# Attention by both parts of V in one pass, with the second film products and the norms of row group 0 moved

### What does this kernel compute?

```python
h = film(rmsnorm(x, norm1_w), cond, film1_w, film1_b)       # x * (1 + scale) + shift
Q, K, V = h @ q_w + q_b, h @ k_w + k_b, h @ v_w + v_b
attn = softmax(einsum('bnd,bmd->bnm', Q, K) * D ** (-0.5))
x = x + (einsum('bnm,bmd->bnd', attn, V) @ proj_w + proj_b)
h = film(rmsnorm(x, norm2_w), cond, film2_w, film2_b)
return x + gelu(h @ mlp_w1 + mlp_b1) @ mlp_w2 + mlp_b2      # hidden width 1024
```

### What was edited?

Attention takes the high part of the probabilities with both parts of V as one moving operand of 512 columns, which fills a whole bank with two halves; the low part still meets only the high part of V. A tile has 8 matmuls of 512 columns and 8 of 256 in place of 24 of 256. VectorE adds both halves to the rows, one after the other, with a wait between. The second film products go to other tiles (two before the tiles, two in tile 0, one each in tiles 1, 2, 5 and 6), and GpSimd norms the rows of group 0 in its tiles 7 and 8.

```diff
+                if t in (7, 8):
+                    pool.wait_ge(coef_ready, 2 * B)
+                    normed_rows(GROUPS, range(2 * t - 14, 2 * t - 12))
...
+                dve.scalar_tensor_tensor(out=x_rows[:, t, :], in0=bank(6 + t % 2)[:, D:2 * D], scalar=row_inv[:, col],
+                                         in1=x_rows[:, t, :], op0=ALU.mult, op1=ALU.add).then_inc(low_attended, 1)
+                dve.wait_ge(low_attended, t + 1)
                 dve.scalar_tensor_tensor(out=x_rows[:, t, :], in0=bank(6 + t % 2, D), scalar=row_inv[:, col],
                                          in1=x_rows[:, t, :], op0=ALU.mult, op1=ALU.add).then_inc(rows_done, 1)
...
+            second_film(0, 2)
             for t in range(TILES):
...
                 if t == 0:
+                    second_film(2, 4)
                     turn_blocks(0)
                 if t in (1, 2):
                     low_V(GROUPS - 1, range(2 * t - 2, 2 * t))
+                    second_film(3 + t, 4 + t)
...
-                if LAG <= t < LAG + 2 * DT * B:
-                    b, k = divmod(t - LAG, 2 * DT)
...
-                    film_products(1, b, lambda n: h_full[:, 0, 0:D], (k,))
-                    if k == 2 * DT - 1:
-                        coefficients(1, b)
-                if t in (TILES - 5, TILES - 4):
-                    normed_rows(GROUPS, 0, range(2) if t == TILES - 5 else range(2, GT))
+                if t in (LAG + 1, LAG + 2):
+                    second_film(2 * DT + t - LAG + 1, 2 * DT + t - LAG + 2)
...
-                n = 0
                 for k in range(KT):
-                    for a, s in PASSES:
-                        last = pe.matmul(bank(6 + t % 2, D), probsT[:, t % 2, a, k, :], V_all[:, t // KT * KT + k, s, :],
-                                         start=(n == 0), stop=(n == KT * len(PASSES) - 1))
-                        n += 1
+                    hi, lo = (probsT[:, t % 2, a, k, :] for a in (HI, LO))
+                    keys = V_all[:, t // KT * KT + k, :, :]
+                    both = keys.rearrange("p a n -> p (a n)")
+                    if k == 0:
+                        pe.matmul(bank(6 + t % 2), hi, both, start=True, stop=False)
+                    pe.matmul(bank(6 + t % 2, D), lo, keys[:, HI, :], start=False, stop=False)
+                    if k > 0:
+                        last = pe.matmul(bank(6 + t % 2), hi, both, start=False, stop=(k == KT - 1))
```

More of the change, by code:

```diff
@@ L182, in film_block_kernel @@
             sem, ("exp_done", "blocks_turned", "probsT_hi", "probsT_ready"))
+        low_attended = sem("low_attended")
         inv_done, attn_done, residual_ready, rows_done = map(
@@ L305, in normed_rows @@
                     t = n * GT + j
-                    pool.tensor_scalar(xn[:, j, :], x_rows[:, t, :], rstd[:, t:t + 1], 0.0, ALU.mult, ALU.add
+                    pool.tensor_scalar(xn[:, j, :], x_rows[:, t % TILES, :], rstd[:, t:t + 1], 0.0, ALU.mult, ALU.add
                                        ).then_inc(xn_done, 1)
@@ L709, in add_attention, with second_film, film_place @@
                 dve.wait_ge(residual_ready, t + 1)
+                dve.scalar_tensor_tensor(out=x_rows[:, t, :], in0=bank(6 + t % 2)[:, D:2 * D], scalar=row_inv[:, col],
+                                         in1=x_rows[:, t, :], op0=ALU.mult, op1=ALU.add).then_inc(low_attended, 1)
+                dve.wait_ge(low_attended, t + 1)
                 dve.scalar_tensor_tensor(out=x_rows[:, t, :], in0=bank(6 + t % 2, D), scalar=row_inv[:, col],
                                          in1=x_rows[:, t, :], op0=ALU.mult, op1=ALU.add).then_inc(rows_done, 1)
+            def second_film(first, end):
+                for n in range(first, end):
+                    b, k = divmod(n, 2 * DT)
+                    film_products(1, b, film_place, (k,))
+                    if k == 2 * DT - 1:
+                        coefficients(1, b)
+            def film_place(n):
+                return h_full[:, n // 2 % 2, n % 2 * D:n % 2 * D + D]
+            dve.wait_ge(film_in[1], 16)
+            dve.wait_ge(wide_in, 16)
+            second_film(0, 2)
             for t in range(TILES):
@@ L735, in _ @@
                     add_attention(t - LAG)
-                if LAG <= t < LAG + 2 * DT * B:
-                    b, k = divmod(t - LAG, 2 * DT)
-                    if t == LAG:
-                        dve.wait_ge(film_in[1], 16)
-                        dve.wait_ge(wide_in, 16)
-                    film_products(1, b, lambda n: h_full[:, 0, 0:D], (k,))
-                    if k == 2 * DT - 1:
-                        coefficients(1, b)
-                if t in (TILES - 5, TILES - 4):
-                    normed_rows(GROUPS, 0, range(2) if t == TILES - 5 else range(2, GT))
+                if t in (LAG + 1, LAG + 2):
+                    second_film(2 * DT + t - LAG + 1, 2 * DT + t - LAG + 2)
                 if t == TILES - 1:
```

### What does the profiler show before the change?

One profiled execution on the slowest core, in us unless ns is written; L12 is line 12 of the kernel. 1 busy time (PEld: TensorE's weight loads), 2 busy tenths in 40 slices (PEclk: granted clock), 3 DMA queues, 4 the chain that ended last, 5 costly groups with the idle time before them and its releaser, 6 DMA issues.

```text
span 224.7 us, 3512 instructions
## 1 busy us (share of the span) xinstructions
PE 219.1 (97%) x1284; PEld 191.8 (85%) x1284; DVE 149.2 (66%) x279; ACT 113.5 (50%) x217; POOL 73.5 (33%) x102
## 2 busy tenths in 40 slices
PE   7899999999999999999999999999999999999994
PEld 4688888888999999999999999888888888889994
DVE  0688676589899998899899963148714871446223
ACT  4286856244533355523477850494449445644440
POOL 1648763002455215653355326046004500200000
PEclk9999999999999999999999999999999999999999
DMA  5975001066658889573565651000610061002002
GB/s 143 384 270 187 4 0 48 3 195 220 240 191 232 244 226 265 185 247 134 187 200 190 202 189 35 0 0 0 214 69 0 7 206 70 0 0 95 3 0 93
DMA packets 17875, 29.08 MB, mean 129 GB/s; under 512 B 2113, under 2 KB 12097, under 8 KB 17730
## 3 DMA queue, kind: packets, MB, share of 16 engines
q1 hardware_dynamic: 15408, 20.47, 30.0%
q10 hardware_dynamic: 2450, 8.39, 9.6%
HBM read 16.79 MB, written 12.06 MB: 128 GB/s over the span
## 4 chain that ended last, share of the span: by engine, by line
PE 93%; DMA 2%; POOL 2%; DVE 1%; SPq 0%; issue 0%; POOLq 0%
PE psum L812 44%; PE psum L929 20%; PE psum L985 9%; PE psum L977 5%; PE psum L983 5%; PE psum L849 3%; DMA raw<-in_qk_weights_dram 2%; PE psum L804 2%; PE psum L881 2%; PE psum L982 1%; PE psum L843 1%; POOL xn L306 1%; POOL rstd L293 1%; SPq L203 0%; PE psum L889 0%; DVE probsT L621 0%
## 5 line engine op out<-in xcount | busy, mean ns | idle before, releaser
L758 DVE TENSOR_TENSOR G_all<-probs,G_all 128x512 fp32r<-128x512 f32 x32 | 22.4, 710 | 43.6 <-ACT G_all L521 43.6
L812 PE MATMUL psum<-hT,w 128*128 128x512 f32 x192 | 49.1, 392 | 0.0
L929 PEld LDWEIGHTS psum<-V_all,probsT 128*128 128x128 f32 x384 | 47.4, 188 | 1.3
L929 PE MATMUL psum<-V_all,probsT 128*128 128x256 f32 x384 | 47.9, 281 | 0.0
L812 PE MATMUL psum<-hT,G_all 128*128 128x512 f32 x192 | 46.5, 392 | 0.0
L521 ACT ACTIVATE probs<-psum,vcol 128x512 f32<-128x512 f32 x32 | 22.1, 690 | 44.1 <-PE psum L812 43.6
L812 PEld LDWEIGHTS psum<-hT,w 128*128 128x128 f32 x192 | 35.5, 188 | 6.8
L812 PEld LDWEIGHTS psum<-hT,G_all 128*128 128x128 f32 x192 | 35.0, 188 | 7.1 <-ACT probs L443 0.2
L454 ACT CAST probsT<-keys_first 128x1024 fp32r<-128x1024 f32 x16 | 16.8, 1048 | 31.8 <-DVE turned L696 14.9
L348 POOL TENSOR_TENSOR x_rows<-x_rows,add_row 128x256 f32<-128x256 f32 x16 | 11.9, 742 | 62.5 <-DVE probsT L701 62.5
L985 PE MATMUL psum<-w,G_all 128*128 128x512 f32 x84 | 30.5, 398 | 0.0
(11 more groups left out here) (92 smaller groups left out, 269.5 us busy)
## 6 DMA issues: line engine op xcount, KB each, us to landing
keys_first<-crossing SPq DMA_DIRECT2D x64, 128.0 KB, 3.3
crossing<-raw ACTq DMA_DIRECT2D x8, 512.0 KB, 3.8
crossing<-turned ACTq DMA_DIRECT2D x7, 512.0 KB, 3.8
out_dram<-x_rows SPq DMA_DIRECT2D x7, 256.0 KB, 3.1
x_rows<-in_x_dram SPq DMA_DIRECT2D x3, 512.0 KB, 7.8
rows_crossing<-raw SPq DMA_DIRECT2D x3, 512.0 KB, 2.6
raw<-rows_crossing SPq DMA_DIRECT2D x12, 128.0 KB, 2.9
raw<-in_mlp_w_dram SPq DMA_DIRECT2D x1, 1024.0 KB, 4.8
```

Source lines behind the costliest of these rows:

```text
L758: dve.tensor_tensor(gelu[:, m, LO, :], gelu_full[:, m % 2, :], gelu[:, m, HI, :].bitcast(F32), ALU.subtract).then_inc(gelu_ready, 1)
L812: last = pe.matmul(dst, stationary(a, k), moving(b, k), start=(n == len(tiles) * len(PASSES) - 1), stop=(n == 0))
L929: last = pe.matmul(bank(6 + t % 2, D), probsT[:, t % 2, a, k, :], V_all[:, t // KT * KT + k, s, :], start=(n == 0), stop=(n == KT * len(PA ...
```

### What were the times without the change?

| what | value |
| --- | --- |
| median time | 226.89 us (226.71 to 226.97) |
| the profiled execution: its time, its span | 226.55 us, 224.7 us |
| TensorE matmul busy | 219.1 us, 97% of the span |
| VectorE busy | 149.2 us, 66% |
| ScalarE busy | 113.5 us, 50% |
| GpSimd busy | 73.5 us, 33% |
| TensorE in the chain of waits | 93% of the span |
| of it the attention matmuls (L929, 384 of 256 columns) | 20% of the span |
| granted clock of TensorE | 1.0 |

### Faster or slower?

New time over old: 1.0066, so slower.

The median is 228.13 us (227.78 to 228.9) against 226.81 us (226.38 to 226.97) of the kernel before, five runs each; the ratio over all runs is 1.0066, with a 95% interval of 1.0044 to 1.0088 (the two medians alone give 1.0058). The profiled execution took 227.78 us, span 225.9 us against 224.7.

What follows compares the result with a forecast made beforehand. The prediction took TensorE to bound the kernel wherever the change acts. Its terms, 0.7 saved by the new matmuls less 0.17 in tile 15 and 0.3 behind the last attention, gave 0.23 us gained: 226.6 us, range 226.0 to 227.1.

Steps and rivals of the forecast that it cites:

- TensorE bounds the kernel, and only what shortens or interrupts it counts: Wherever the change acts, the chain of waits is TensorE's own matmuls; most work of VectorE, ScalarE and GpSimd is hidden.
- The new form saves 0.05 us per tile, 0.7 us in all: Attention on TensorE: fewer instructions, same columns, 2.84 us down to 2.79; about 0.7 us over 16 tiles after some discount.
- The moved film products cost nothing: On VectorE, they fall largely into idle time, such as 1.27 us ahead of the first row maximum; priced at zero.
- The norms moved to GpSimd: On GpSimd, the norms are ready long before their transposes; priced at zero.
- In tile 15 the attention behind the row maximum loses 0.17 us more: VectorE's second addition reaches TensorE here: the row maximum waited only 0.26 us, the attention already lost 0.18; 0.17 more lost.
- The product with the last rows loses 0.3 us: Behind the last attention, rows come at 138.96 in place of 138.48; the product began at 138.65, so TensorE stalls 0.3 us.
- The strongest way to be slower: Tiles 5 and 6: film products and both additions make VectorE's probabilities late, TensorE loses some 0.5 us a tile; 227.5 us.
- Slower by over 0.2%: Whole kernel: chance 0.12, against 0.55 for within 0.2% and 0.33 for faster by over 0.2%.

### Why was the prediction wrong?

The main cause of the 1.3 us: VectorE's second addition per tile, which starts 0.52 us behind the first, makes VectorE late at three places of TensorE's program. Against the kernel before these lose 0.60 us (ahead of the attention of tile 4, and here only together with the moved coefficients), 0.41 us (ahead of the attention of tile 12) and 0.52 us (at the first MLP product with the last rows), while the new matmuls give back only about 0.2 us. With the second addition left out the kernel took 226.82 us, with the old attention and the moves kept 227.03 us, and with the old form (24 matmuls, one addition) in just four of the sixteen tiles 227.15 us, all the same as the kernel before (226.85) within the measurement; with the attention part alone, without the moves that make room for it, it took 231.4 us. The forecast was a gain of 0.23 us, so the direction was wrong as well as the size. Its steps:

- *TensorE bounds the kernel, and only what shortens or interrupts it counts.* This held: the other tiles' additions are hidden. With two additions and no film product VectorE's probabilities follow each other in 5.03 us (76.58 to 81.61), TensorE's tiles in 5.60.
- *The new form saves 0.05 us per tile, 0.7 us in all.* This term was over three times too large. An attention with its scores takes 5.60 us after and 5.61 before, 2.82 us for the attention in place of 2.84; over sixteen tiles about 0.2 us. The columns that stream through are the same, and with them nearly all of the time. The 2.79 us that the saving was read from were one stretch of the kernel before, at the start of the second MLP product; its next four pairs, at 141.77 to 143.18 us, take 1.41 us, which makes 2.82 us for eight.
- *The moved film products cost nothing.* This step failed and cost the most, 0.60 us. Beside one addition it is true: with the old attention and the moves the kernel took 227.03 us. Beside two it is not. What cost was less the product, which stood in tile 6 before too, than the coefficients behind it (two small VectorE steps), which the forecast did not price: they stand ahead of the probabilities that TensorE needs for the attention of tile 4, and hold them up by 1.35 us beside the 0.52 of the second addition. The first coefficient step, 0.16 us by itself in the kernel before, took 1.13 us. With that product and its coefficients moved on to tile 8 this wait vanished, and the kernel took 227.32 us (226.98 for the kernel before beside it). The norms moved to GpSimd, priced at nothing as well, did cost nothing: TensorE's transposes of them, at 108.80 us, wait for nothing.
- *In tile 15 the attention behind the row maximum loses 0.17 us more.* The place was right, the size too small: 0.41 us. The forecast gives no working for 0.17; the 0.48 us of an addition less the 0.26 us that the row maximum waited would be 0.22. In fact the second addition starts 0.52 us behind the first, which leaves 0.26, and the split of the normed columns in front of the row maximum holds VectorE 0.13 us longer (0.97 us in place of 0.76, with 0.89 in place of 0.76 up to the next start): 0.39 of the 0.41 us.
- *The product with the last rows loses 0.3 us.* Right place, 0.52 us measured: its matmul begins 0.40 us late (at 139.73, where 139.33 was due), and the one behind it another 0.11 us.
- *The strongest way to be slower*, probabilities late through film product and both additions in tiles 5 and 6, was what happened, though once and not in each tile. Slower by over 0.2% had a chance of 0.12.

The forecast's own sum is off by a little too: 0.23 us off 226.89 is 226.66 us, not 226.6. With the measured terms the sum is 0.60 + 0.41 + 0.52 - 0.2 = 1.3 us lost, as the medians show (228.13 - 226.81).

### What carries over to other kernels?

When work is taken from the limiting engine and given to another, price both sides from several rows: here the same columns in fewer instructions were worth 0.01 to 0.02 us per tile, and half a microsecond on the other engine was too much for that. Idle time of the second engine as an average is no room: follow its slack from tile to tile up to each hand-over. Twelve tiles with two additions cost nothing; the loss came out where other work, too, stood ahead of a hand-over, and at the end of the stage. The end of a stage, where the limiting engine wants the result of its own last product, has little slack: here 0.17 us in the kernel before (rows finished at 138.48, wanted at 138.65).

### What did the runs show of the hardware?

A VectorE step on 4 columns took 0.16 us (in the kernel before, at 76.96 us), 0.44 us (with the old attention and the moves, at 71.47) and 1.13 us (in the changed kernel, at 72.56). Each longer one ends when a GpSimd instruction ends. The timeline of GpSimd with the old attention and the moves, and then that of the changed kernel:

```profile
71.11 0.80 POOL L328 TENSOR_SCALAR w<-raw 128x512 fp32r<-128x512 f32 x1
```

```profile
72.33 1.34 POOL L331 TENSOR_TENSOR w<-raw,w 128x512 fp32r<-128x512 f32 x1
```

The first ends at 71.91, as 71.47 + 0.44; the second at 73.67, where 72.56 + 1.13 is 73.69. With the attention part alone the step took 1.12 us from 101.19, to 102.31, and the GpSimd instruction beside it ended at 102.29. In the kernel before GpSimd was idle at that time, from 76.64 to 81.32 us. A small step of VectorE can so cost nearly as much as the large GpSimd instruction that it happens to meet, and a delay of half a microsecond decides which one it meets. In tile 15 the order turned: in the kernel before VectorE's split of the normed columns began first (116.85, 0.76 us) and the GpSimd addition beside it (117.04) took 1.17 us; in the changed kernel the GpSimd addition began first (117.42, 0.74 us) and the split (117.74) took 0.97 us. The Trainium skill states this in the page "SBUF — State Buffer", section "Who interferes with whom": a VectorE instruction with two inputs in SBUF contends with a GpSimd instruction that reads SBUF, over a shared pair of ports that works as an exclusive lock, and the order of issue decides which of the two is blocked; the two ends above, 71.91 and 73.67 to 73.69 us, and the turned order in tile 15 agree with that.

A wait cost TensorE more than its idle time: at all three places of the changed kernel the first matmul of 512 columns took 0.50 us in place of 0.39, and the next began 0.34 us behind it in place of 0.23, in an execution whose mean granted clock was 0.999.
